# Eight transformer rows: loads in pieces, scores on two halves of the array, scales spread by TensorE, spare products in early gaps

**Profile.** One profiled execution on the slowest core, in us unless ns is written; L12 is line 12 of the kernel. 1 busy time (PEld: TensorE's weight loads), 2 busy tenths in 40 slices (PEclk: granted clock), 3 DMA queues, 4 the chain that ended last, 5 costly groups with the idle time before them and its releaser, 6 DMA issues.

```text
span 324.8 us, 7467 instructions
## 1 busy us (share of the span) xinstructions
PE 292.7 (90%) x2576; PEld 230.1 (71%) x2576; DVE 210.2 (65%) x715; ACT 134.5 (41%) x315; POOL 102.5 (32%) x231
## 2 busy tenths in 40 slices
PE   3489476999689999999998999999999999999985
PEld 2365254896487787767875788878869787687784
DVE  6665926668748887889797867774676473553130
ACT  2141132424333345654454544554354345635621
POOL 2250030536714347304462235235432230021010
PEclk9999997599979999999999999999999999999999
DMA  7997799827530056033033030002003002100000
GB/s 232 224 174 151 205 228 207 186 65 203 118 96 0 3 135 155 19 85 78 1 91 88 23 88 6 4 18 55 26 0 93 21 0 55 41 17 8 16 18 16
DMA packets 33464, 26.38 MB, mean 81 GB/s; under 512 B 23428, under 2 KB 29668, under 8 KB 33332
## 3 DMA queue, kind: packets, MB, share of 16 engines
q1 hardware_dynamic: 31428, 23.12, 29.7%
q10 hardware_dynamic: 2000, 2.79, 2.9%
HBM read 19.51 MB, written 6.36 MB: 80 GB/s over the span
## 4 chain that ended last, share of the span: by engine, by line
PE 83%; DMA 8%; DVE 3%; issue 2%; POOL 1%; ACT 1%; SPq 1%; DVEq 0%; POOLq 0%
PE ps_work L1809 16%; PE ps_work L1949 14%; PE ps_pv L1906 9%; PE ps_work L1989 9%; PE ps_near L1858 5%; PE ps_far L1882 5%; DMA kq<-mxA_dram 3%; PE ps_near L1915 3%; PE ps_work L1838 3%; PE ps_far L1886 3%; DMA mxA_dram<-mtA 2%; PE ps_near L1809 2%; PE ps_near L1865 2%; DMA x_all<-in_x_dram 2%; PE ps_work L1796 2%; PE ps_work L1832 2%
## 5 line engine op out<-in xcount | busy, mean ns | idle before, releaser
L862 ACT ACTIVATE pt<-ps_far 128x512 f32<-128x512 f32 x96 | 55.6, 599 | 54.3 <-PE ps_far L1886 27.6
L1268 DVE TENSOR_REDUCE nmaxN<-ps_near 128x4 f32<-128x512 f32 x64 | 42.8, 684 | 16.1 <-PE ps_near L1858 15.7
L1906 PE MATMUL ps_pv<-pt,va 128*32 128x128 f32 x768 | 35.8, 286 | 0.0
L1264 DVE CUSTOM_DVE_ANT_0 ps_near<-ps_near,maskq 128x128 f32<-128x128 f32 x128 | 32.9, 325 | 4.2 <-PE ps_near L1865 4.2
L669 POOL TENSOR_TENSOR suhid<-suhid,wb 128x256 f32<-128x256 f32 x24 | 19.8, 834 | 38.0 <-DVE suhid L1386 20.1
L1989 PE MATMUL ps_work<-xht,upw 128*128 128x128 f32 x256 | 31.3, 277 | 0.5 <-ACT xht L871 0.5
L1989 PEld LDWEIGHTS ps_work<-xht,upw 128*128 128x128 f32 x256 | 29.8, 192 | 1.4 <-ACT xht L871 0.9
L1809 PE MATMUL ps_work<-dnw,ups_sb 128*128 128x256 f32 x128 | 29.2, 381 | 1.7 <-issue 1.7
L1949 PE MATMUL ps_work<-xht,wg_sb 128*128 128x128 f32 x192 | 28.0, 292 | 0.0
L1906 PEld LDWEIGHTS ps_pv<-pt,va 128*32 128x32 f32 x768 | 17.1, 110 | 14.9 <-issue 11.2
L702 POOL TENSOR_SCALAR_AFFINE_SELECT pt<-pt 128x512 f32<-128x512 f32 x32 | 20.0, 637 | 24.2 <-ACT pt L862 24.1
(11 more groups left out here) (146 smaller groups left out, 509.3 us busy)
## 6 DMA issues: line engine op xcount, KB each, us to landing
kq<-kq_dram SPq DMA_DIRECT2D x32, 128.0 KB, 3.5
kq_dram<-kqp SPq DMA_DIRECT2D x24, 128.0 KB, 2.7
qt<-xq_dram SPq DMA_DIRECT2D x48, 64.0 KB, 2.2
kq<-kq_dram SPq DMA_DIRECT2D x32, 64.0 KB, 2.9
xq_dram<-xqp SPq DMA_DIRECT2D x24, 64.0 KB, 1.7
upq_sb<-in_upq_dram SPq DMA_DIRECT2D x1, 1024.0 KB, 5.3
ups_sb<-in_ups_dram SPq DMA_DIRECT2D x4, 256.0 KB, 4.5
dns_sb<-in_dns_dram SPq DMA_DIRECT2D x2, 512.0 KB, 7.6
```

The costliest lines, as they stand in the source:

```text
L862: a.activation(pt_of(key, r)[:], heads(far.bank(key, r)[:], P), ACT.Exp, scale=float(HD0 if s == "A" else HD1) ** -0.5).then_inc(exp_ready, 1)
L1264: last = v.tensor_tensor_reduce(out=src[:, j * P:(j + 1) * P], in0=src[:, j * P:(j + 1) * P], in1=maskq[:], op0=ALU.add, op1=ALU.max, scal ...
L1268: v.tensor_reduce(dst, src, AX_X, ALU.max, negate=True).then_inc(near.done(key, r), 1)
L1906: last = m.matmul(pv.bank(use, r)[j * PVW:(j + 1) * PVW, (k % 4) * P:(k % 4 + 1) * P], value, pt_of(key, r)[:, j, :], start=True, stop=Tru ...
```

**Timings so far.**

| | before |
|---|---|
| time, median of 3 runs | 327.45 us (325.31 to 328.3) |
| time of the profiled execution | 326.71 us |
| its span | 324.8 us |
| TensorE (PE) busy | 292.7 us, 90% |
| VectorE (DVE) busy | 210.2 us, 65% |
| ScalarE (ACT) busy | 134.5 us, 41% |
| GpSimd (POOL) busy | 102.5 us, 32% |
| moved by DMA | 26.38 MB |
| chain that ended last | PE 83%, DMA 8%, DVE 3% |
| scale loads | ups 4 of 256 KB, dns 2 of 512 KB |

**Task.**

```python
x = x + xattn0(layernorm(x), ctx, Wq, Wkv, Wout)    # 16 heads of 16, causal
x = x + moe(layernorm(x), router, gate, up, down)   # top 2 of 8 experts, F = 96, all experts computed
x = x + xattn1(layernorm(x), ctx, ctx)              # 32 query heads of 8 on 8 key heads, no mask
x = x + ffn(layernorm(x), ...)                      # 256 -> 1024 -> 256
# ffn: w = (q - 7.5) * scale (one scale for each 64 inputs), plus a low-rank product for each of the two weights
```

**Patch.** The large loads (rows, up, down, gate and up weights, expert down weights) become pieces, all on the SP queue, placed between the transfers of queries and keys. The keys of the second attention lose their zero rows: the terms of one group of heads lie in partitions 0 to 49 and those of the other from 64 on, and each score product takes one half of the rows; the products of the two halves follow each other in pairs that write two banks. The row maxima's products become 128 columns wide, twice as many. The scales are loaded once, 2 rows each, and spread over the partitions by eight TensorE products (K = 2) into the pv banks; VectorE multiplies from there, and GpSimd adds the low-rank part. GpSimd also takes the low bfloat16 parts and the set-up fills, and ScalarE the copies of the transposed maxima. Ten calls of a pair of products of a constant (128 x 512 bfloat16), whose result nobody reads, are placed in TensorE's list. The lists of all engines and the ring orders are new throughout.

```diff
+HALF = P // 2
+GROUP_OF = (0, 1, 2, 2, 3, 3, 3, 3)
...
-        kz1 = sb("kz1", [P, 2, KV1 // 2, ROWS, P], BF16)
+        kb1 = sb("kb1", [P, KV1 // 2, ROWS, P], BF16)
...
             def queries_in(r, s):
-                sp.wait_ge(xq_out[QUERY_PART[s]], 16 * (r + 1))
+                part = QUERY_PART[s]
+                sp.wait_ge(xq_out[part], 16 * (r + 1))
                 if r >= 2:
                     sp.wait_ge(far.full, far.at(("B", N1 - 1), r - 2) + 1)
-                sp.dma_start(qt1[r % 2][2 * s * HD1:2 * (s + 1) * HD1].rearrange("p h t -> p (h t)"),
-                             xq_dram[r, QUERY_PART[s]].rearrange("c (d h) t -> (c d) (h t)", d=HD1)).then_inc(xq_in[r % 2], 16)
+                for half in range(2):
+                    first = half * HALF + s * HD1
+                    sp.dma_start(qt1[r % 2][first:first + HD1].rearrange("p h t -> p (h t)"),
+                                 xq_dram[r, part, half].rearrange("(d h) t -> d (h t)", d=HD1)).then_inc(xq_in[r % 2], 16)
...
             def context_in(r, half):
                 if half == 0:
-                    sp.wait_ge(kz_zeroed, 3)
+                    sp.wait_ge(kb_ones, 1)
                     sp.wait_ge(ck_out, 16)
                 for s in range(TERMS):
-                    first = (2 * s + half) * HD1
-                    sp.dma_start(kz1[first:first + HD1, half].rearrange("p u r t -> p (u r t)"),
+                    first = half * HALF + s * HD1
+                    sp.dma_start(kb1[first:first + HD1].rearrange("p u r t -> p (u r t)"),
                                  ck_dram[KEY_PART[s], half * L // 2:(half + 1) * L // 2].rearrange("(d u) x -> d (u x)", d=HD1)).then_inc(ck_in, 16)
 
-                first = 2 * TERMS * HD1 + 2 * half
-                sp.dma_start(kz1[first:first + 2, half].rearrange("p u r t -> p (u r) t"),
-                             ones[:].broadcast_to([2, KV1 // 2 * ROWS, P])).then_inc(ck_in, 16)
-
-            def rows_in(r):
-                sp.dma_start(x_all[:, 1:ROWS, :], x[1:ROWS].rearrange("r p d -> p r d")).then_inc(x_in, 16)
-                sp.dma_start(ct_all[:, 1:ROWS, :], ctxt[1:ROWS].rearrange("r p t -> p r t")).then_inc(ct_in, 16)
...
+            def rows_in(r, n):
+                first, last = GROUP_OF.index(n), GROUP_OF.index(n) + GROUP_OF.count(n)
+                sp.dma_start(x_all[:, first:last, :], x[first:last].rearrange("r p d -> p r d")).then_inc(x_in[n], 16)
+                sp.dma_start(ct_all[:, first:last, :], ctxt[first:last].rearrange("r p t -> p r t")).then_inc(ct_in[n], 16)
...
+            def scales_in(r):
+                sp.dma_start(ups_in.rearrange("a (c n) -> a c n", n=H), ups.rearrange("(c a) n -> a c n", a=2)).then_inc(ld_scales, 16)
+                sp.dma_start(dns_in.rearrange("a (c n) -> a c n", n=D), dns.rearrange("(c a) n -> a c n", a=2)).then_inc(ld_scales, 16)
...
+            def up_weights_in(r, n):
+                c, half = n // 2, slice(n % 2 * 512, (n % 2 + 1) * 512)
+                sp.dma_start(upq_sb[:, c, half], upq[c * P:(c + 1) * P, half]).then_inc(ld_up, 16)
...
+            def gate_up_weights_in(r, n):
+                c = n % 2
+                to, src = (wg_sb, wg) if n < 2 else (wu_sb, wu)
+                sp.dma_start(to[:, c, :], src[c * P:(c + 1) * P]).then_inc(ld_moe, 16)
...
-            sp.dma_start(x_all[:, 0, :], x[0]).then_inc(x0_in, 16)
-            sp.dma_start(ct_all[:, 0, :], ctxt[0]).then_inc(ct0_in, 16)
+            sp.dma_start(x_all[:, 0, :], x[0]).then_inc(x_in[0], 16)
+            sp.dma_start(ct_all[:, 0, :], ctxt[0]).then_inc(ct_in[0], 16)
             sp.dma_start(wkv_sb[:], wkv).then_inc(ld_kv, 16)
             sp.dma_start(wq_sb[:], wq.rearrange("(c p) n -> p c n", p=P)).then_inc(ld_q, 16)
-            up_weights_in(0)
-            rows_in(0)
+            rows_in(0, 1)
+            lora_in(0)
+            up_weights_in(0, 3)
+            rows_in(0, 2)
+            up_weights_in(0, 0)
+            up_weights_in(0, 1)
+            biases_in(0)
+            up_weights_in(0, 2)
             keys_queries_out(0, 0)
+            scales_in(0)
             keys_queries_out(0, 1)
+            down_weights_in(0, 3)
...
+            def low_p(r):
+                pool.wait_ge(kq_mid, r + 1)
+                wait_past(pool, kq_out[2], 16 * r)
+                g.tensor_tensor(kqp[:, 2], heads(kqres[:], P), kqp[:, 1], ALU.subtract).then_inc(kq_low, 1)
...
+            def low_rank_added(r, w, s, n):
+
+                if r == 0:
+                    dn, ready = w is dnw, deq_dn_ready if w is dnw else deq_up_ready
+                    w, s = (t[:].rearrange("p c n -> p (c n)")[:, n * 512:(n + 1) * 512] for t in (w, s))
+                    wait_taken(pool, pv, ("S", N_LORA // 2 + n if dn else n), 0)
+                    wait_taken(pool, pv, ("L", N_LORA // 2 + n if dn else n), 0)
+                    g.tensor_tensor(w, w, s, ALU.add).then_inc(ready, 1)
...
+            def dequantise(r, b):
+
+                if r == 0:
+                    dn, n = divmod(b, N_LORA // 2)
+                    if n == 0:
+                        dve.wait_ge(ld_dn if dn else ld_up, LD_DN if dn else LD_UP)
+                    dve.wait_ge(scale_mm, b + 1)
+                    q, s = (t[:].rearrange("p c n -> p (c n)")[:, n * 512:(n + 1) * 512] for t in ((dnq_sb, dns_sb) if dn else (upq_sb, ups_sb)))
+                    v.scalar_tensor_tensor(s, q, -7.5, pv.bank(("S", b), 0)[:], ALU.add, ALU.mult).then_inc(pv.done(("S", b), 0), 1)
...
+            def fill_spare(r):
+                v.memset(spare[:], 1.0).then_inc(spare_ready, 1)
...
+            def spread_scales(r, b):
+                if b == 0:
+                    pe.wait_ge(ld_scales, 32)
+                    pe.wait_ge(block_rows_ready, 2)
+                wait_free(pe, pv, ("S", b), 0)
+                dn, n = divmod(b, N_LORA // 2)
+                scales = (dns_in if dn else ups_in)[:, n * 512:(n + 1) * 512]
+                m.matmul(pv.bank(("S", b), 0)[:], block_rows[dn], scales, start=True, stop=True).then_inc(scale_mm, 1)
+
+            def keep_busy(r, n):
+                key = ("W", n)
+                pe.wait_ge(spare_ready, 1)
+                wait_free(pe, pv, key, 0)
+                for _ in range(2):
+                    last = m.matmul(pv.bank(key, 0)[:], spare[:, 0:P], spare[:], start=True, stop=True)
+                last.then_inc(pv.done(key, 0), 1)
...
+            def natural_n(r, u):
+                keys = [("N", "nat", 2 * u + half) for half in range(2)]
+                for key in keys:
+                    wait_free(pe, near, key, r)
+                if u == 0:
+                    if r == 0:
+                        pe.wait_ge(ck_in, 2 * 16 * TERMS)
+                    pe.wait_ge(xq_in[r % 2], 2 * 16 * TERMS * (r // 2 + 1))
+
+                for j in range(4):
+                    for half in range(2):
+                        terms = slice(half * HALF, half * HALF + TERMS * HD1)
+                        last = m.matmul(near.bank(keys[half], r)[:, j * P:(j + 1) * P], qt1[r % 2][terms, 4 * u + j, :], kb1[terms, u, r, :],
...
+            def shifted_b(r, u):
+                wait_past(pe, exp_ready, far.at(("B", 2 * u + 1), r) - 1)
+                if u == 0:
+                    pe.wait_ge(mx_in["B"][r % 2], 32 * (r // 2 + 1))
+                for half in range(2):
+                    terms = slice(half * HALF, half * HALF + TERMS * HD1 + 2)
+                    last = m.matmul(far.bank(("B", 2 * u + half), r)[:], kb1[terms, u, r, :], qt1[r % 2][terms, 4 * u:4 * u + 4, :], start=True,
+                                    stop=True)
+                last.then_inc(far.full, 2)
...
-            pe.wait_ge(ident_ready, 2)
+            keep_busy(0, 0)
+            keep_busy(0, 1)
+            keep_busy(0, 2)
+            keep_busy(0, 3)
+            keep_busy(0, 4)
             rows_p(0)
+            keep_busy(0, 5)
             keys_queries(0)
             rows_p(1)
+            lora(0, 0)
+            keep_busy(0, 6)
             keys_queries(1)
             rows_p(2)
+            keep_busy(0, 7)
+            spread_scales(0, 0)
+            lora(0, 1)
+            lora(0, 2)
```

More of the change, by code:

```diff
@@ L172, in build @@
         bdn_sb = sb("bdn_sb", [P, D])
-        upa_sb = sb("upa_sb", [R, D])
-        upb_sb = sb("upb_sb", [R, H])
-        dna_sb = sb("dna_sb", [R, H])
+        low_wide, low_narrow = sb("low_wide", [P, 2, H]), sb("low_narrow", [P, D])
+        upa_sb, upb_sb, dna_sb = low_narrow[0:R], low_wide[0:R, 0], low_wide[0:R, 1]
+        ups_in, dns_in = (low_wide[first:first + 2].rearrange("a c n -> a (c n)") for first in (32, 64))
+        block_rows = [low_narrow[first:first + 2, 0:P] for first in (32, 64)]
         dnb_sb = sb("dnb_sb", [R, D])
@@ L185, in build @@
         minus_one = sb("minus_one", [P, 1])
+        spare = sb("spare", [P, 512], BF16)
         x_all = sb("x_all", [P, ROWS, D])
@@ L391, in context_rows_in @@
             def context_rows_in(r):
```

(453 more changed lines are left out.)

1511 lines of the change are left out of this document (582 added, 929 removed), and 129 rows, old and new, of tables (FAR, NEAR, PV, WORK).

**Predicted.** The prediction took TensorE to bound the kernel. Its terms summed as 327 - 14 - 4 - 6 - 1 + 4 = 306 us, stated as 305, range 289 to 319.

**Effect.** Change in run time: +3.3%.

The changed kernel takes 341.16 us (median of four runs, 335.76 to 343.63) beside 326.68 us before (four runs as well): slower, by a ratio of 1.0326 with a 95% interval of 1.0202 to 1.0450. The profiled execution took 339.01 us, its span is 337.3 us.

What follows compares the result with a forecast made beforehand.

Steps and rivals of the forecast that it cites:

- The scores on two halves: Second attention's scores, late: useful rows only, in two overlapping array halves; 14 us saved of 46.8 us.
- Loads in pieces: Early: a load of one row block instead of seven (7.11 us) for the second block saves about 4 us.
- Spare products: Early, TensorE at half speed at first: spare products and loads that leave fewer holes win back 6 us.
- "Perhaps 4 us" of added products: Eight small scale products and twenty spare products added on TensorE; perhaps 4 us fall outside idle time.
- The early terms: Early gains: 4 us second block's load, 6 us speed and holes, 1 us dropped scale loads; against them 4 us added products.
- that the late stretch stays full: 110 to 300 us: TensorE, busy 188.14 of 190 us, taken as the bound, so less work there saves time.
- The rival named beforehand: Halves do not overlap, TensorE waits for VectorE's maxima, GpSimd's low terms delay keys: +6 us, 333; chance of slower 0.10.

**Why the prediction was wrong.**

It forecast 305 us; the kernel took 341.16 us, and 326.68 before. Step by step:

**The scores on two halves: right, and about the size.** The forecast was 14 us less TensorE work, out of 46.8 us of busy time. These 46.8 us overlap their neighbours: each product counted beyond the end of the one before it, the scores went from 31.9 to 20.9 us, 11.0 less. With both halves forced onto the same rows of the array the kernel took 354.8 us, 13.6 us more. The gain is real and still in the measured time. The Trainium skill, TensorEngine Tiling (Array Packing), section Key Properties, says that different tiles of the array can run in parallel; the run agrees, with 20.9 us against 35.0 us for the same products.

**Loads in pieces: right for the load, not separated in time.** The forecast was 4 us for the second block's rows, and fewer holes. The load of seven row blocks (7.11 us on the chain before) left the chain, and TensorE's idle time in the first 70 us fell from 21.0 to 9.2 us; the added products took 17.4 us in the same stretch.

**Spare products: right for the first products, wrong that they keep the clock.** The first projections ran in 1.10 us instead of 2.02. Cutting each pair to one product of 8 columns made the median 4.3 us longer, but the runs overlap, and only 1.3 us of it stand in the trace before 70 us. And from 20 to 64 us the granted clock was 0.50, and the same eight products took 2.00 us again at 48 us. The forecast had 6 us for this and the holes together.

**"Perhaps 4 us" of added products: mis-sized.** The scale products take 11.6 us of TensorE and the spare ones 7.2, since eight scale products of 512 columns in 4-byte floats cost up to 2.00 us each at the lower clock. They fill what the loads in pieces had freed. The early terms together were to gain 7 us (4, 6 and 1, less these 4). After one fifth of the 2360 products that both kernels share, the two are level, at 96.9 us before and 97.2 after; the changed kernel has done 3.2 us more of the low-rank products by then, so that about 3 us are gained. Yet the added products alone do not explain the time: with the scale products cut to 8 columns, 3.0 us of TensorE instead of 11.6, the kernel still took 338.75 us, 2.4 less. TensorE then waited longer for keys (11.6 instead of 7.8 us) and ran at the lower clock from 66.9 to 77.2 us.

**The step that failed: that the late stretch stays full.** The forecast took TensorE as the bound from 110 us on (188.14 of 190 us busy before) and subtracted from that. After the change it is busy for 180.88 of those 190 us, and between 100 and 200 us for 90.55 instead of 98.34, at a granted clock of 0.91 instead of 1.00, which at half speed for 17 of the 100 us costs some 8.5 us more, by estimate. This starvation, the waits and the lower clock together, is the main cause of the measured outcome: the second fifth of the shared products, from about 97 us on, takes 67.8 us instead of 58.4, with 6.5 us idle instead of 0.4 and 53.6 us in these products instead of 43.9, and that is 9.4 of the 12.5 us by which the span grew. In the three fifths behind it the 7.4 us that the scores save are lost again to 6.0 us more idle time and 4.2 us more in the shared products.

Where the starvation comes from is shown in part. The new lists set the first score of a sequence 8.1 to 16.0 us after the last use of the buffer that its keys and queries must be loaded into (sequences 4 to 7; 23.1 to 40.3 us before, by the start and end times in the two traces), while issuing and landing that load takes about 8 us; for sequences 4 and 5 the 8.1 and 8.3 us already hold the wait. A third buffer, with every list in the same order, brought the time to 333.18 us, 8.0 less: the largest step that one edit gave back, and it took away a wait of 33.3 us on the SP queue. Yet in its trace the second fifth still takes 65.8 us. The other waits there, for row maxima at 137 us and for the second attention's queries at 154 us, end with transfers issued on the same queue; that its order makes them late was not tested.

**The clock belongs to it.** Before, the granted clock stayed at 1.00 from 94 us almost to the end; after, it was 0.50 from 108 to 115 and from 139 to 149 us, each time behind waits for transfers (1.9 us at 106 to 108, 1.5 us before 138). With the third buffer a hole of 1.5 us at 105 us was left, and the clock fell there; with that hole filled by eight spare products it stayed at 1.00 past 115 us, and at a hole left open from 143 to 146 us it fell again. Not every hole does this: 1.2 us at 171 us in the kernel before and 1.3 us at 168 us in the changed one left it at 1.00. What the filling gives in time the runs' spread hides (322.94 to 339.36 us). The Trainium skill, TensorE: Matmul & The Clock Gate, section HAM oscillation, says that waits for transfers between bursts of products let the clock fall, so that the next burst starts slow. The trace agrees in kind at both of these places, but not in size: the waits in that section's example are about 3 to 5 us long, and here 1.5 and 1.9 us were followed by the lower clock.

**The rival named beforehand** had the halves fail to overlap, VectorE's maxima hold TensorE up and GpSimd's low parts delay the keys, ending at 333 us. The side was right, the reasons were not: the halves overlap, TensorE waits 1.2 us in all for VectorE's maxima of the second attention, and the SP queue waits 0.3 us in all for GpSimd's low parts of the keys (one of them, 1.17 us at 13 us, stands on the chain).

**What stays open.** With the third buffer and the small scale products the kernel took 329.5 us, beside 328.31 before: level, where the halves' 11.0 us should still show. TensorE is then still idle for 8.6 of the 100 us from 100 on, at a clock of 0.90, and its waits for keys, queries and row maxima end with pieces that share the SP queue with others. Giving these transfers another queue, or the new products the old order of work, was not tried.

**What to carry to other kernels.**

A saving on the bounding engine counts only as long as everything that feeds it has slack: before moving work forward in a list, compare the distance between the last use of a buffer and the first use of its next contents with the time to issue and land the load. Filler products kept the clock up where they filled a hole and did nothing for it where TensorE was working, and what they gain in time was not shown here; small products that are cheap late are dear early, when the clock is low. To price work on an engine, shrink it and look at what the engine waits for then, and at what clock it runs: 8.6 us of scale products were removed here, and 2.4 us came off.

**Unexpected on the hardware.**

TensorE stayed at the lower clock while it was hardly idle. The changed kernel from 20 to 60 us, columns as above:

```profile
20.00:60.00 40.00, 36.33 (x168) 21.74 (x168) 21.36 (x105) 11.95 (x23) 17.32 (x22) 0.50 0.71 151
```

It was busy for 36.33 of 40 us and without a hole from 33 to 60 us, yet the clock rose only at 64 us. What it lacked no run here shows.

Where the records of the clock begin late, the page's 1.00 before them means nothing: the kernel before shows 1.00 until 52.8 us, and eight projections took 2.02 us at 15 us, as long as at 0.50. Durations of equal products tell the clock there.
